# A perceiver block on one core: the order of the feed-forward behind its branch, at the joint of its halves and at its end

## The diff under test

The two-pass program comes first behind the branch and the three-pass program second. The 16 transposes of the second half's tokens are spread over steps 2 to 5, four in each, and go into the gate bank of that step; in these steps up is multiplied ahead of gate, and gate waits for the turned quarter to be split. The first gate and up of the second half come ahead of the first half's last down-projection, and at the end gate and up of the last step come ahead of the last three down-projections. The first four tiles are stored by one transfer that ScalarE issues in the middle of the second half, the last four by one transfer each.

```diff
--- before.py
+++ after.py
@@ -241,7 +241,7 @@
         T_BANK = (5, 6, 5, 6)
         QN_BANK = (4, 7, 4, 7, 6, 7, 6, 7)
         X2_BANK = (0, 1, 4, 7)
-        X3_BANK = ((5, 6, 7, 0), (4, 5, 6, 7))
+        X3_BANK = ((5, 6, 7, 0), (2, 0, 2, 0))
         GATE_BANK = (2, 0)
         UP_BANK = (3, 1)
 
@@ -341,10 +341,10 @@
                         load_gu(2 * it + (first + u), u)
                         wait_alone(sp, d_lo, 2 * it + (n - 1))
                         load_d(2 * it + (first + u), u)
-            for i in range(0, NT, 2):
-                sp.wait_ge(x3_made, i + 2)
-                sp.dma_start(out[:, i:i + 2, :], xres[:, i:i + 2, :]).then_inc(out_stored, 16)
-            sp.wait_ge(out_stored, 16 * NT // 2)
+            for i in range(NT // 2, NT):
+                sp.wait_ge(x3_made, i + 1)
+                sp.dma_start(out[:, i, :], xres[:, i, :]).then_inc(out_stored, 16)
+            sp.wait_ge(out_stored, 16 * (NT // 2 + 1))
 
         @block.gpsimd
         def _(pool):
@@ -776,19 +776,11 @@
                 if i < NT - 1:
                     project2(i)
 
-            def turn_x3(half):
-                pe.wait_ge(xh_made, 16 + 4 * half + 4)
-                if half == 0:
-                    pe.wait_ge(qn_made, NT)
-                    pe.wait_ge(l_read, NT)
-                else:
-                    pe.wait_ge(x2_made, NT)
-                    pe.wait_ge(x3_lo, 4)
-                for k in range(DC):
-                    b = bank[X3_BANK[half][k]]
-                    for c in range(4):
-                        ins = pe.transpose(b[:, c * P:(c + 1) * P], xh3[:, 4 * half + c, k * P:(k + 1) * P], ident[:])
-                    ins.then_inc(x3_filled, 1)
+            def turn_x3(half, k):
+                b = bank[X3_BANK[half][k]]
+                for c in range(4):
+                    ins = pe.transpose(b[:, c * P:(c + 1) * P], xh3[:, 4 * half + c, k * P:(k + 1) * P], ident[:])
+                ins.then_inc(x3_filled, 1)
 
             def feed_forward(lhs_w, rhs_w):
                 def gate_up(n, par, half, w, dst, filled):
@@ -797,7 +789,21 @@
                                   lambda b: xn3T[half][:, b, k, :], k == 0, k == DC - 1, lhs_w)
                     ins.then_inc(filled, 1)
 
-                def down(n, par, first, last):
+                def rows_in(n, par, half, turn=None):
+                    pe.wait_ge(gu_lo, n + 1)
+                    if not (isinstance(n, int) and n < 2):
+                        pe.wait_ge(h_made, n - 1)
+                    if turn is None:
+                        gate_up(n, par, half, 0, bank[GATE_BANK[par]], g_filled)
+                        gate_up(n, par, half, 1, bank[UP_BANK[par]], u_filled)
+                    else:
+
+                        turn_x3(1, turn)
+                        gate_up(n, par, half, 1, bank[UP_BANK[par]], u_filled)
+                        pe.wait_ge(x3_lo, DC + turn + 1)
+                        gate_up(n, par, half, 0, bank[GATE_BANK[par]], g_filled)
+
+                def down(n, par, first=False, last=False):
                     pe.wait_ge(h_lo, n + 1)
                     pe.wait_ge(d_lo, n + 1)
                     for t in range(4):
@@ -807,40 +813,46 @@
                             ins.then_inc(acc_filled, 1)
                     ins.then_inc(d_done, 1)
 
-                def ffn_step(n, par, half, prev, tokens=False):
-                    pe.wait_ge(gu_lo, n + 1)
-                    if not (isinstance(n, int) and n < 2):
-                        pe.wait_ge(h_made, n - 1)
-                    gate_up(n, par, half, 0, bank[GATE_BANK[par]], g_filled)
-                    if tokens:
-                        turn_x3(1)
-                    gate_up(n, par, half, 1, bank[UP_BANK[par]], u_filled)
-                    if prev:
-                        down(n - 1, 1 - par, False, False)
-
-                for half in range(2):
-                    base_n = half * NJ
-                    ffn_step(base_n, 0, half, False)
-                    ffn_step(base_n + 1, 1, half, False, tokens=half == 0)
-                    if half:
-                        pe.wait_ge(x3_made, 4)
-                    else:
-                        pe.wait_ge(x3_lo, 2 * DC)
-                    down(base_n, 0, True, False)
-                    with pe.Fori(0, (NJ - 2) // 2) as it:
-                        for u in range(2):
-                            ffn_step(2 * it + (base_n + 2 + u), u, half, True)
-                    down(base_n + NJ - 1, 1, False, True)
-
-            turn_x3(0)
+                rows_in(0, 0, 0)
+                rows_in(1, 1, 0)
+                pe.wait_ge(x2_made, NT)
+                down(0, 0, first=True)
+                pe.wait_ge(xh_made, 3 * NT)
+                for k in range(DC):
+                    rows_in(2 + k, k % 2, 0, turn=k)
+                    down(1 + k, 1 - k % 2)
+                with pe.Fori(0, (NJ - 6) // 2) as it:
+                    for u in range(2):
+                        rows_in(2 * it + 6 + u, u, 0)
+                        down(2 * it + 5 + u, 1 - u)
+                rows_in(NJ, 0, 1)
+                down(NJ - 1, 1, last=True)
+                rows_in(NJ + 1, 1, 1)
+                pe.wait_ge(x3_made, 4)
+                down(NJ, 0, first=True)
+                with pe.Fori(0, (NJ - 4) // 2) as it:
+                    for u in range(2):
+                        rows_in(2 * it + (NJ + 2 + u), u, 1)
+                        down(2 * it + (NJ + 1 + u), 1 - u)
+                rows_in(2 * NJ - 2, 0, 1)
+                rows_in(2 * NJ - 1, 1, 1)
+                down(2 * NJ - 3, 1)
+                down(2 * NJ - 2, 0)
+                down(2 * NJ - 1, 1, last=True)
+
+            pe.wait_ge(xh_made, 16 + 4)
+            pe.wait_ge(qn_made, NT)
+            pe.wait_ge(l_read, NT)
+            for k in range(DC):
+                turn_x3(0, k)
             project2(NT - 1)
             pe.wait_ge(x3_lo, DC)
             pe.wait_ge(x2_made, NT - 1)
             some_wide = pe.value_load(wide[0:1, 0:1], min_val=0, max_val=1)
-            with pe.If(some_wide > 0):
+            with pe.If(some_wide < 1):
+                feed_forward(((HI, HI), (HI, LO)), ((HI, HI), (LO, HI)))
+            with pe.Else():
                 feed_forward(PASSES, PASSES)
-            with pe.Else():
-                feed_forward(((HI, HI), (HI, LO)), ((HI, HI), (LO, HI)))
 
         @block.scalar
         def _(act):
@@ -985,12 +997,9 @@
                     ins = act.copy(pbd[rows, :, n, :], p2T[rows, :, :])
                 ins.then_inc(pbd_made, 1)
 
...
             sqrt_(0, 3)
             x2t_out(0)
@@ -1032,29 +1041,37 @@
                 if i + 1 < NT:
                     pbd_out(i + 1)
 
-            def ffn_step(n, par, more=True, tokens=False, root=False):
+            def ffn_step(n, par, more=True, turn=None, root=False):
                 d_hi_(n, par)
                 if more:
                     gu_hi_(n + 1, 1 - par)
                 if root:
                     sqrt_(1, 6)
+                if turn is not None:
+                    x3_out(1, turn)
                 act.wait_ge(g_filled, n + 1)
                 if not (isinstance(n, int) and n < 1):
                     act.wait_ge(h_made, n)
                 act.activation(sg[:], bank[GATE_BANK[par]][:], ACT.Silu, scale=WSCALE).then_inc(g_made, 1)
-                if tokens:
-                    x3_out(1)
                 act.wait_ge(h_made, n + 1)
                 if not (isinstance(n, int) and n < 2):
                     act.wait_ge(d_done, n - 1)
                 act.copy(hT[:, par, HI, :], hf[:]).then_inc(h_hi, 1)
 
-            x3_out(0)
+            for k in range(DC):
+                x3_out(0, k)
             ffn_step(0, 0, root=True)
-            ffn_step(1, 1, tokens=True)
-            with act.Fori(0, NJ - 2) as it:
+            ffn_step(1, 1)
+            for k in range(DC):
+                ffn_step(2 + k, k % 2, turn=k)
+            with act.Fori(0, (NJ - 4) // 2) as it:
                 for u in range(2):
-                    ffn_step(2 * it + 2 + u, u)
+                    ffn_step(2 * it + 6 + u, u)
+            act.wait_ge(x3_made, 4)
+            act.dma_start(out[:, 0:NT // 2, :], xres[:, 0:NT // 2, :]).then_inc(out_stored, 16)
+            with act.Fori(0, (NJ - 4) // 2) as it:
+                for u in range(2):
+                    ffn_step(2 * it + (NJ + 2 + u), u)
             ffn_step(2 * NJ - 2, 0)
             ffn_step(2 * NJ - 1, 1, more=False)
 
@@ -1356,22 +1373,21 @@
                 if i == 5:
                     ln_start(0)
 
...
-            def ffn_step(n, par, more=True, tokens=None):
+            def x3_low(half, k):
+                b = bank[X3_BANK[half][k]]
+                dve.wait_ge(x3_hi, DC * half + k + 1)
+                dve.tensor_tensor(xn3T[half][:, LO, k, :], b[:], xn3T[half][:, HI, k, :].bitcast(F32),
+                                  ALU.subtract).then_inc(x3_lo, 1)
+
```

(50 more changed lines are left out.)

## What the kernel has to compute

```python
x = x + xattn(layernorm(x), ctx, ctx, mask, ...)
x = x + attn(layernorm(x), ...)
wg, wu, wd = w_gate / 127, w_up / 127, w_down / 127   # int32 weights, hidden width 1536
gate = einsum('bsd,hd->bsh', layernorm(x), wg)
up = einsum('bsd,hd->bsh', layernorm(x), wu)
x = x + einsum('bsh,dh->bsd', silu(gate) * up, wd)
```

## Baseline

| | |
|---|---|
| time, median of 3 runs (lowest to highest) | 799.33 us (798.84 to 800.98) |
| profiled execution: its own time, its span | 799.51 us, 797.8 us |
| PE busy in the span | 752.7 us (94%) |
| DVE busy | 501.7 us (63%) |
| ACT busy | 329.0 us (41%) |
| feed-forward in the span | 652 us to the end |

### Profiler output for the unedited kernel

The page is one execution under the profiler, slowest core; times in us unless marked ns, Lnnn a source line. Parts: engine busy times, 40 slices in busy tenths (PEclk is TensorE's granted clock), DMA queues, the critical chain, the costliest instruction groups (busy, mean ns, idle before and its releaser), DMA issues.

```text
span 797.8 us, 15899 instructions
## 1 busy us (share of the span) xinstructions
PE 752.7 (94%) x5873; PEld 593.3 (74%) x5873; DVE 501.7 (63%) x921; ACT 329.0 (41%) x642; POOL 356.7 (45%) x445
## 2 busy tenths in 40 slices
PE   6989999999999999999999999899897779999997
PEld 5768888888888888888888888646653347887885
DVE  5823574565566466456457556748599986657564
ACT  5424434334235244244343323402454465545452
POOL 3824674664665656557457455400699200000000
PEclk9989999999999999999999999999999999999999
DMA  8321212012021111201201131200020013444442
GB/s 322 127 105 62 79 58 87 30 57 85 30 84 58 52 63 56 85 30 56 85 30 56 33 150 44 93 1 1 1 81 1 1 48 106 152 141 136 154 127 113
DMA packets 18099, 61.40 MB, mean 77 GB/s; under 512 B 2192, under 2 KB 4880, under 8 KB 15120
## 3 DMA queue, kind: packets, MB, share of 16 engines
q1 hardware_dynamic: 18064, 60.90, 22.3%
HBM read 58.80 MB, written 2.10 MB: 76 GB/s over the span
## 4 chain that ended last, share of the span: by engine, by line
PE 83%; DVE 11%; ACT 2%; issue 2%; DMA 1%; DVEq 0%; SPq 0%; ACTq 0%
PE bank L484 69%; PE bank L696 3%; PE bank L523 3%; PE bank L540 2%; DVE Pn L1161 1%; DVE p L1344 1%; PE bank L531 1%; DVE hqsq L1308 1%; DVE dq L1306 1%; DVE xres L1091 1%; DVE s L1342 1%; DVE m L1335 1%; DMA ctxs<-in_ctx 1%; DVE lg L1332 1%; DVE r L1072 1%
## 5 line engine op out<-in xcount | busy, mean ns | idle before, releaser
L484 PE MATMUL bank<-ctxT,wkT 128*128 128x512 f32 x768 | 187.9, 394 | 8.0 <-DVE ctxT L1115 7.6
L484 PE MATMUL bank<-wvT,ctxT 128*128 128x512 f32 x768 | 189.5, 396 | 0.0
L484 PEld LDWEIGHTS bank<-ctxT,wkT 128*128 128x128 f32 x768 | 141.1, 189 | 35.9 <-issue 8.3
L484 PEld LDWEIGHTS bank<-wvT,ctxT 128*128 128x128 f32 x768 | 140.8, 188 | 27.6
L393 POOL TENSOR_TENSOR ctxT<-ctxs,ctxT 128x2048 fp32r<-128x2048 f32 x15 | 69.0, 4603 | 98.2 <-ACT ctxT L858 98.2
L484 PE MATMUL bank<-xn3T,wT 128*128 128x512 f32 x384 | 93.8, 397 | 3.2 <-issue 3.2
L854 ACT COPY V<-bank 128x512 f32<-128x512 f32 x64 | 37.6, 587 | 134.2 <-PE bank L484 133.9
L1178 DVE COPY PT<-bank 128x512 f32<-128x512 f32 x64 | 43.8, 687 | 77.3 <-PE bank L523 77.3
L484 PEld LDWEIGHTS bank<-xn3T,wT 128*128 128x128 f32 x384 | 73.0, 191 | 20.4 <-issue 4.0
L917 ACT ACTIVATE Pn<-Pn,nmax 128x257 f32<-128x257 f32 x128 | 63.7, 499 | 51.5 <-DVE nmax L1166 51.5
L1161 DVE TENSOR_TENSOR Pn<-bank,biasmask 128x257 f32<-128x257 f32 x128 | 49.7, 420 | 53.0 <-PE bank L484 53.0
(11 more groups left out here) (152 smaller groups left out, 1015.9 us busy)
## 6 DMA issues: line engine op xcount, KB each, us to landing
ctxs<-in_ctx SPq DMA_DIRECT2D x15, 1024.0 KB, 4.8
w_int<-in_ffn_w SPq DMA_DIRECT2D x24, 512.0 KB, 3.6
w_scan<-in_ffn_w SPq DMA_DIRECT2D x16, 576.0 KB, 3.7
w_int<-in_ffn_w SPq DMA_DIRECT2D x24, 256.0 KB, 2.6
xres<-in_x_bt SPq DMA_DIRECT2D x2, 1024.0 KB, 11.0
xres<-in_x_tb SPq DMA_DIRECT2D x1, 2048.0 KB, 7.7
out<-xres SPq DMA_DIRECT2D x4, 512.0 KB, 3.1
masku<-in_mask SPq DMA_DIRECT2D x16, 64.2 KB, 4.3
```

The costliest lines, as they stand in the source:

```text
L484: ins = pe.matmul(dst, lhs(a), rhs(b), start=first and n == 0, stop=last and n == len(passes) - 1)
```

## Timing with the edit

New time over old: 1.0076, so slower.

The changed kernel took 805.56 us, median of 6 runs (804.14 to 808.69), against 800.15 us, median of 6 (798.45 to 801.36), for the kernel before: a ratio of 1.0076, 95% interval 1.005 to 1.0103. It is slower, by 5.4 us, and the time lies above the predicted range. The profiled execution took 808.69 us, the longest of the six, in a span of 807.0 us.

A forecast was written before the change was run, and what follows sets the result against it. TensorE was taken to set the feed-forward's pace, a step repeating every 5.44 us. The terms +2.2 - 0.7 + 1.3 - 0.4 = +2.4, less a little for slack, gave 801.3 us, range 798.3 to 804.0.

The forecast's parts named there:

- A chain of about 7.4 us from gate to gate in the turning steps: Steps 2 to 5: in-order ScalarE and VectorE work makes 7.4 us between gate starts; TensorE stands about 1.5 us in each.
- Most of the branch's idle time and of the low clock go: Feed-forward entry: most of 3.15 us idle and of the slow matmuls (7.34 us against 5.4) behind the branch goes.
- gate 2 starts only about 1.8 us earlier: Second half's entry: normalisation of tokens 4 to 7, ending at 658.66 us, puts gate 2 near 667.4 instead of 669.2.
- The joint saves 0.7 us: Where the two halves join: the wait for the last hidden tile is saved, about 0.7 us.
- The end loses 1.3 us: Last steps: ScalarE's step 23 waits for down 21, a 1.8 us stall where 0.5 was lost before, so 1.3 more.
- The stores of single tiles give back 0.4 us: Kernel's end: storing the last tile alone gives back 0.4 us.
- The turns put gate 6 2.2 us behind: Steps 2 to 5: after gate 2's earlier start, three periods of 7.4 us leave gate 6 starting 2.2 us behind.
- The sentence on the other side: Turning steps: copies interleave better, turns stall under 0.4 us, branch and join gain in full: 795.5 us; faster had 0.13.

## Afterwards

### Why the prediction was right in its direction and too small

The main cause of the measured outcome is the order of ScalarE's and VectorE's work in the four steps that now turn the second half's tokens. Each puts the turned quarter behind a 1024-column weight split for the next step, and TensorE, which multiplies up meanwhile, waits for it ahead of gate: 2.08, 1.35, 1.37 and 1.35 us. With the turned quarter put ahead of the splits in both lists and nothing else changed, the kernel took 798.11 us instead of 805.56, and was a little faster than the kernel before (ratio 0.998, interval 0.9969 to 0.9991). The forecast had foreseen this cause and most of its size; what it missed most lies at the kernel's end.

- *A chain of about 7.4 us from gate to gate in the turning steps, against 5.9 of TensorE's own work: right.* The gates of these steps stand 7.57 us apart. With the turned quarter first the step takes 5.94 us and TensorE doesn't wait.
- *Most of the branch's idle time and of the low clock go, but gate 2 starts only about 1.8 us earlier, because the normalisation of the other tokens sets it: right.* The 3.15 us shrink to nothing and gate 2 is 1.94 us earlier, 8.62 us behind the end of the normalisation, where the forecast had 8.7. With the branch put back alone, TensorE stood 2.81 us again, and gate 2 came only 0.5 us later. The order of the lists is a part of these 8.62 us: with the turned quarter ahead of the splits the wait of 2.08 us ahead of gate 2 went too, behind the same normalisation.
- *The joint saves 0.7 us: right*, 0.67.
- *The end loses 1.3 us, since ScalarE's last step waits for a down-projection that now comes late: right*, 1.31; with the old order there the wait fell from 1.66 to 0.34 us.
- *The stores of single tiles give back 0.4 us: this is the step that failed.* The tail behind the last down-projection's start grew from 6.35 to 8.42 us, by 2.07 instead of falling by 0.4, a miss of 2.5 us. I took the branch for a matter of the entry, and the sum had no term for its other end. The usual case now has to jump over the unused program at the end, and code is fetched there while the DMA engines store the result. A 16 KB fetch of 1.05 us starts at 804.05 us, and the last eight packets of the store start only behind it, at 805.09, and end at 806.09, where the rest of the store is through at about 804.1. Counted from the end of the last sum, the tail is 5.1 us with this fetch. With the three-pass program put first again there is no fetch, and the tail is 2.5 us; with the stores put back in pairs the fetch and the tail of 5.1 us stay. Without the fetch the single stores seem to help as forecast, 2.5 us against 3.1 before the change, though no run changed them alone there. The fetch's price is read from these tails and not from the whole time: with the three-pass program first the median fell by 0.8 us only, to 804.8, within the noise; there the pause behind the branch, 2.81 us, was back at the entry. What the order of the two programs is worth in all stays open.
- *The turns put gate 6 2.2 us behind: too small.* It was 4.3 us behind in the profile. Some 0.6 us of the miss are the difference between 7.4 and 7.57 and small delays. The other 1.5 are the clock: behind the first wait, 2.08 us, the granted clock of gate 2 was 0.53, close to the lower of its two levels, 1.2 GHz, and its eight matmuls took 3.69 us instead of 2.11. This is not in every execution: in two other kernels with the same entry and waits of 2.05 and 2.06 us at the same place, the granted clock stayed at 1.00, which is 2.4 GHz. Nor is it shown to be the wait's doing: in this execution the clock also fell in code that the change doesn't touch, to a mean of 0.91 from 600 to 640 us, where the kernel before kept 1.00 with the same waits (2.60 and 2.61 us ahead of the same matmuls).

Without the fallen clock the terms add up to -1.9 + 4.7 - 0.7 + 1.3 + 2.1 = +5.5 us, and the medians differ by 5.4, a closer agreement than runs from 804.14 to 808.69 us can vouch for. The forecast sum was +2.4, less some slack. Of the 3.1 us that it lacks, 2.5 are the tail with the fetch and 0.7 the turns.

The sentence on the other side, copies that interleave so well that the turns stall under 0.4 us, described not this kernel but the one with the turned quarter ahead of the splits. That one reached 798.1 us, not the 795.5 named, and its profile still shows the fetch at the end and the 1.66 us wait of the last down-projection.

On the fetch, the Trainium skill, "Runtime: NRT & Kernel Launch", section "Instruction fetch mechanics", says that code comes in 16 KiB blocks by a DMA queue of the sequencer's own and that a taken branch out of the current window forces a fetch. The trace agrees on the block: every fetch on queue 8 has 16,384 bytes. It agrees on the branch as well: before the change such fetches start at 652.8, 655.8 and 659.8 us, in and behind the pause at the branch, and none in the last 60 us; after it none starts there, and the last two start at 800.1 and 804.1 us, at the end of the taken program. With the three-pass program first again they start at 653.5 and 656.6 us, and none in the last 19 us. That such a fetch holds up a store is what the tails above show.

### What to carry to other kernels

Ahead of putting a new piece of work into a step, write down for each in-order engine what stands in front of it in that step; a copy of 0.6 us behind a split of 1.05 and 1.23 us is late by the split. A faster entry is worth only what the next chain lets through, here 0.5 us of 2.8 between two profiles with the clock at 1.00. A branch has two ends: placing the usual case first moves the jump to its end, and where that end is the kernel's, the code fetch can meet the last store, as it did in all four profiles here that have it.

### What the runs showed of the hardware

- A fetch of 16 KB of code at the kernel's end took 0.96 to 1.47 us, and data packets waited for it: in four profiles the store's last share starts within 0.02 us of the fetch's end. In the three of them with 2 KB packets its first packet then took 0.23 us, where 0.084 is usual in the same store.
- A wait alone doesn't tell whether TensorE's clock falls. Behind 3.15 us idle the kernel before had a granted clock of 0.70 over the next 5.6 us; behind 2.81 us with the three-pass program first it stayed at 1.00; behind the same wait of 2.05 to 2.08 us it fell in one profile, to 0.53 over 3.6 us, and not in two others. In unchanged code, ahead of the same matmuls, it fell behind a wait of 2.60 us in that profile and not behind 2.61 us in the kernel before.
